# Plain queries transposed for their squares in a self attention, and a new order of its last phases

### What does this kernel compute?

```python
def rmsnorm(x, w):
    var = mean(x * x, axis=-1, keepdims=True)
    return w * (x * rsqrt(var + EPS))
q = (h @ Wq + bq).reshape(b, n, 32, 128)      # h = layernorm(x)
k = (h @ Wk + bk).reshape(b, n, 32, 128)
v = (h @ Wv + bv).reshape(b, n, 32, 128)
q, k = rmsnorm(q, gq), rmsnorm(k, gk)
attn = softmax(einsum("bhnd,bmhd->bhnm", q, k) / sqrt(128))
x = x + einsum("bhnm,bmhd->bnhd", attn, v).reshape(b, n, 4096) @ Wo + bo
x = x + cross_attention(layernorm(x), ctx)    # the next sublayer
```

### What was edited?

A query head leaves the projection bank once, with its bias, as plain values `q_plain`. High and low parts are split from there, TensorE transposes `q_plain` (four transposes a head), and ScalarE writes the squares over `q_plain`, from which VectorE reduces. The bank is still handed back by the step that makes the low part. The lists of all engines in a phase are reordered; the last two phases get lists of their own instead of slots in the ordinary one; and cross attention's start puts its first three query projections between the transposes of the second half's layer norm.

```diff
-                        q, _ = use(PROJ_USES, "q", h, st)
-                        pe.wait_ge(proj_free, q + 1 + RING)
+                        pe.wait_ge(q_ready, st.n * HPG + h + 1)
                         pe.wait_ge(turn_free, n + 1)
                         for c in range(CHUNKS):
-                            out, at = core.turn[bank][:, at_chunk(c)], at_chunk(c)
-                            pe.matmul(out, qT.lo[:, st.ring, h, at], ident_r[:], start=True, stop=False)
-                            last = pe.matmul(out, qT.hi[:, st.ring, h, at], ident_r[:], start=False, stop=True)
+                            last = pe.transpose(core.turn[bank][:, at_chunk(c)], q_plain[:, at_chunk(c)], core.ident[:])
...
+                def queries_out(st, h):
+                    if st.live:
+                        n, bank = use(PROJ_USES, "q", h, st)
+                        act.wait_ge(proj_ready, n + 1)
                         if st.n or h:
                             step, other = (st, 0) if h else (Step(st.n, 1), HPG - 1)
                             last, _ = use(TURN_USES, "q", other, step)
                             act.wait_ge(turn_free, last + 1 + RING)
-                        act.activation(sq_q[:], core.turn[bank], ACT.Square, scale=float(P) ** -0.5)\
+                        act.activation(q_plain[:], core.proj[bank], ACT.Identity, bias=bias_q[:, st.par, h:h + 1])\
+                            .then_inc(q_ready, 1)
+                def queries_hi(st, h):
+                        act.wait_ge(q_ready, st.n * HPG + h + 1)
+                        act.copy(qT.hi[:, st.ring, h, :], q_plain[:]).then_inc(q_hi_ready, 1)
+                def square_queries(st, h):
...
+                        act.activation(q_plain[:], core.turn[bank], ACT.Square, scale=float(P) ** -0.5)\
                             .then_inc(sq_q_ready, 1)
...
-                        dve.scalar_tensor_tensor(qT.lo[:, st.ring, h, :], core.proj[bank], bias_q[:, st.par, h:h + 1],
-                                                 qT.hi[:, st.ring, h, :].bitcast(F32), ALU.add, ALU.subtract)\
-                            .then_inc(proj_free, 1)
+                        dve.tensor_tensor(qT.lo[:, st.ring, h, :], q_plain[:], qT.hi[:, st.ring, h, :].bitcast(F32),
+                                          ALU.subtract).then_inc(proj_free, 1)
...
-            for n in range(1, STEPS + 2):
+            for n in range(1, STEPS):
...
                     weigh(cur, 0)
+                    turn_probs(cur, 3)
+                    keys_values(new, 2, 0)
                     scores(cur, 6)
-                    keys_values(new, 2, 0)
-                    turn_probs(cur, 3)
                     keys_values(new, 2, 1)
-                    turn_queries(new, 0)
...
                 project_keys(0)
                 norm.turn(pe, 4)
+                project_query(0, 0, 0, 0)
+                norm.turn(pe, 5)
+                project_query(0, 0, 1, 0)
+                norm.turn(pe, 6)
+                project_query(0, 1, 0, 0)
+                norm.turn(pe, 7)
+                turn_keys(0)
```

More of the change, by code:

```diff
@@ L377, in self_attention @@
         rms = sb("rms", [P, 2, HPG])
-        sq_q = sb("sq_q", [P, TOKENS])
-        bo = sq_q[:]
+        q_plain = sb("q_plain", [P, TOKENS])
         ss_q = sb("ss_q", [P, HPG, CHUNKS])
@@ L451, in self_attention @@
         at_batch = lambda b: slice(b * SEQ, (b + 1) * SEQ)
-        first = Step(0, 0)
-        AHEAD = [("kv", 0), ("kv", 1), ("ctx", 0), ("ctx", 1)] + [("q", i) for i in range(KC)]
+        first, late, last = Step(0, 0), Step(STEPS - 2, 0), Step(STEPS - 1, 0)
         def phases(phase):
-            for n in range(1, STEPS + 2):
+            for n in range(1, STEPS):
                 phase(Step(n, 0), Step(n, 1), Step(n, 2))
@@ L599, in phase @@
                     key_means(new, 0)
                     key_rms(new, 0)
+                    weights_lo(new, 0)
                     normalise(new, 0)
+                    weights_lo(new, 1)
+                    divide(cur, 2)
+                    out_weights_lo(new, 0)
+                    out_weights_lo(new, 1)
                     key_means(new, 1)
-                    divide(cur, 2)
-                    split_ahead(new, 1)
                     key_rms(new, 1)
                     normalise(new, 1)
+                    query_means(new, 0)
@@ L607, in phase @@
                     divide(cur, 3)
-                    split_ahead(new, 2)
-                    out_weights_lo(new, 1)
-                    weights_lo(new, 1)
                     divide(cur, 4)
-                    split_ahead(new, 3)
                     weights_lo(new, 2)
+                    weights_lo(new, 3)
                     divide(cur, 5)
[L615 to L618, removed]
+                    divide(cur, 6)
@@ L619, in phase @@
                     key_means(new, 2)
                     key_rms(new, 2)
+                    normalise(new, 2)
+                    query_rms(new, 0)
                     query_means(new, 1)
-                    normalise(new, 2)
+                    query_rms(new, 1)
                     key_means(new, 3)
                     key_rms(new, 3)
-                    divide(cur, 6)
-                    split_ahead(new, 5)
-                    query_rms(new, 1)
                     normalise(new, 3)
@@ L651, in _ @@
                 phases(phase)
-                for piece in range(6, 8):
-                    split_ahead(Step(STEPS, 0), piece)
+                divide(late, 7)
+                ahead.lower_kv(pool, 0, 0)
+                divide(last, 0)
+                divide(last, 1)
+                ahead.lower_kv(pool, 0, 1)
+                divide(last, 2)
+                divide(last, 3)
+                divide(last, 4)
+                following.scale(pool, 0)
+                divide(last, 5)
+                divide(last, 6)
+                ahead.lower_context(pool, 0)
+                divide(last, 7)
+                following.scale(pool, 1)
+                ahead.lower_context(pool, 1)
+                following.scale(pool, 2)
+                ahead.lower_q(pool, 0, 0, 0)
+                following.scale(pool, 3)
+                ahead.lower_q(pool, 0, 0, 1)
+                ahead.lower_q(pool, 0, 0, 2)
+                ahead.lower_q(pool, 0, 0, 3)
             @block.vector
@@ L708, in query_squares @@
                         dve.wait_ge(sq_q_ready, st.n * HPG + h + 1)
-                        dve.tensor_reduce(ss_q[:, h, :], sq_q[:].rearrange("p (c d) -> p c d", d=P), AX.X, ALU.add)\
+                        dve.tensor_reduce(ss_q[:, h, :], q_plain[:].rearrange("p (c d) -> p c d", d=P), AX.X, ALU.add)\
                             .then_inc(turn_free, 1)
@@ L771, in phase @@
                     row_max(cur, 0)
                     add_out(old, 1)
+                    keys_lo(cur, 2)
+                    row_max(cur, 1)
+                    scaled_max(cur, 0)
                     inverse(old, 7)
-                    scaled_max(cur, 0)
+                    scaled_max(cur, 1)
                     out_lo(old, 2)
-                    keys_lo(cur, 2)
+                    probs_lo(old, 6)
+                    inverse(cur, 0)
+                    keys_lo(cur, 3)
+                    row_max(cur, 2)
@@ L777, in phase @@
                     take_keys(new, 0)
-                    probs_lo(old, 6)
-                    next_lo(new, 0)
+                    probs_lo(old, 7)
+                    scaled_max(cur, 2)
                     values_lo(new, 0)
[L781 to L788, removed]
@@ L789, in phase @@
-                    row_max(cur, 2)
-                    scaled_max(cur, 2)
                     take_keys(new, 1)
                     values_lo(new, 1)
+                    inverse(cur, 1)
+                    key_sums(new, 0)
+                    out_lo(old, 3)
                     probs_lo(cur, 0)
-                    out_lo(old, 3)
-                    next_lo(new, 2)
+                    inverse(cur, 2)
                     row_max(cur, 3)
+                    scaled_max(cur, 3)
                     queries_lo(new, 0)
-                    scaled_max(cur, 3)
+                    row_max(cur, 4)
@@ L799, in phase @@
+                    inverse(cur, 3)
                     probs_lo(cur, 1)
                     add_out(old, 2)
-                    next_lo(new, 3)
-                    inverse(cur, 2)
-                    row_max(cur, 4)
+                    keys_lo(new, 0)
                     key_sums(new, 1)
+                    scaled_max(cur, 4)
+                    query_squares(new, 0)
                     add_out(old, 3)
+                    probs_lo(cur, 2)
                     row_max(cur, 5)
-                    scaled_max(cur, 4)
@@ L808, in phase @@
                     scaled_max(cur, 5)
[L809 to L813, removed]
                     keys_lo(new, 1)
-                    queries_lo(new, 1)
-                    next_statistics(new, 1)
                     probs_lo(cur, 3)
```

(298 more changed lines are left out.)

128 lines of the change are left out of this document (28 added, 100 removed).

### Where does the old version spend its time?

The page is one execution under the profiler, slowest core; times in us unless marked ns, Lnnn a source line. Parts: engine busy times, 40 slices in busy tenths (PEclk is TensorE's granted clock), DMA queues, the critical chain, the costliest instruction groups (busy, mean ns, idle before and its releaser), DMA issues. The chain is left out here.

```text
span 2430.3 us, 38064 instructions
## 1 busy us (share of the span) xinstructions
PE 2291.9 (94%) x13576; PEld 1934.8 (80%) x13576; DVE 1444.7 (59%) x3266; ACT 1178.0 (48%) x2795; POOL 1136.9 (47%) x1535
## 2 busy tenths in 40 slices
PE   6999999999999999978999999899989879999977
PEld 5888888888888888866888888668868878888856
DVE  5666666666666666655666666642246445666644
ACT  4555555555555555554545544320024435556531
POOL 6555555555555555454333443122146235446432
PEclk9999999999999999989999999899989889999988
DMA  3111111111111011011111110021033020000000
GB/s 105 35 38 38 38 38 38 38 38 38 38 38 31 15 33 45 28 35 63 44 44 43 43 44 16 10 77 52 0 95 97 2 68 30 14 17 14 1 31 35
DMA packets 88591, 94.08 MB, mean 39 GB/s; under 512 B 17776, under 2 KB 65008, under 8 KB 88432
## 3 DMA queue, kind: packets, MB, share of 16 engines
q1 hardware_dynamic: 88432, 91.99, 12.0%
HBM read 85.68 MB, written 6.29 MB: 38 GB/s over the span
## 5 line engine op out<-in xcount | busy, mean ns | idle before, releaser
L192 PE MATMUL quad<-weights_split,hT_hi 128*128 128x512 f32 x768 | 319.1, 416 | 8.5 <-DVE weights_split L840 7.2
L194 PE MATMUL quad<-weights_split,hT_hi 128*128 128x512 f32 x768 | 303.6, 395 | 0.0
L193 PE MATMUL quad<-weights_split,hT_lo 128*128 128x512 f32 x768 | 301.5, 393 | 0.0
L2033 POOL TENSOR_SCALAR latent_probs<-latent_probs,latent_rsum 128x320 f32<-128x320 f32 x128 | 137.3, 1084 | 168.8 <-DVE latent_rsum L2091 168.8
L540 POOL TENSOR_TENSOR self_probs<-self_probs,self_rsum 128x256 f32<-128x256 f32 x256 | 157.1, 614 | 117.1 <-DVE self_rsum L730 114.4
L929 ACT ACTIVATE self_probs<-quad,self_nmax,self_rms_q 128x256 f32<-128x256 f32 x256 | 144.9, 566 | 71.7 <-DVE self_nmax L723 70.0
L192 PEld LDWEIGHTS quad<-weights_split,hT_hi 128*128 128x128 f32 x768 | 145.3, 189 | 40.0 <-issue 11.8
L194 PEld LDWEIGHTS quad<-weights_split,hT_hi 128*128 128x128 f32 x768 | 144.9, 189 | 32.8
L737 DVE TENSOR_TENSOR self_probsT_lo<-turns,self_probsT_hi 128x256 fp32r<-128x256 f32 x256 | 108.0, 422 | 104.4 <-ACT self_probsT_hi L938 103.1
L560 POOL TENSOR_TENSOR weights_split<-weights_raw,weights_split 128x384 fp32r<-128x384 f32 x120 | 121.5, 1012 | 102.2 <-ACT weights_split L876 97.9
L193 PEld LDWEIGHTS quad<-weights_split,hT_lo 128*128 128x128 f32 x768 | 145.8, 190 | 21.3
(11 more groups left out here) (357 smaller groups left out, 7326.1 us busy)
## 6 DMA issues: line engine op xcount, KB each, us to landing
weights_raw<-in_L_attn_Wq_dram SPq DMA_DIRECT2D x16, 512.0 KB, 4.1
weights_raw<-in_L_attn_Wk_dram SPq DMA_DIRECT2D x16, 512.0 KB, 5.1
weights_raw<-in_L_attn_Wv_dram SPq DMA_DIRECT2D x16, 512.0 KB, 6.1
weights_raw<-in_L_attn_Wo_dram SPq DMA_DIRECT2D x16, 512.0 KB, 6.9
weights_raw<-in_L_xattn_q_dram SPq DMA_DIRECT2D x8, 1024.0 KB, 5.5
context_raw_o<-in_L_xattn_o_dram SPq DMA_DIRECT2D x8, 1024.0 KB, 5.3
experts_raw<-in_L_experts_dram SPq DMA_DIRECT2D x8, 1024.0 KB, 5.2
latent_raw<-in_L_xattn_q_dram SPq DMA_DIRECT2D x4, 768.0 KB, 4.8
```

What stands on the lines that cost most here:

```text
L192: pe.matmul(out, a_hi, b_lo, start=start, stop=False)
L193: pe.matmul(out, a_lo, b_hi, start=False, stop=False)
L194: return pe.matmul(out, a_hi, b_hi, start=False, stop=stop)
L2033: pool.tensor_scalar(row, row, rsum[:, j % 2, qc:qc + 1], None, ALU.mult)\
```

### What were the times without the change?

| what | value |
|---|---|
| median of three runs | 2436.02 us (2434.16 to 2439.42) |
| the profiled execution, its time | 2432.61 us |
| the profiled execution, its span | 2430.3 us |
| TensorE matmul busy | 2291.9 us (94%) |
| VectorE busy | 1444.7 us (59%) |
| ScalarE busy | 1178.0 us (48%) |
| GpSimd busy | 1136.9 us (47%) |
| mean granted clock | 0.969 |

### Faster or slower?

New time over old: 0.9871, so faster.

The changed kernel takes 2405.51 us (median of four runs, 2401.95 to 2407.96), against 2436.66 us for the kernel before (median of its four runs). The ratio is 0.9871, with a 95% interval of 0.9854 to 0.9888: faster by 31 us, or 1.3%. Its profiled execution took 2407.96 us, with a span of 2405.4 us.

What follows compares the result with a forecast made beforehand. The prediction took TensorE alone to bound self attention, where the change acts most. From 2436 us it took 29 us for cheaper query turns and 9 us for the seam, giving 2398 us, range 2384 to 2414.

Steps and rivals of the forecast that it cites:

- TensorE alone sets the time in the phases: Self attention: over 940 us TensorE is busy 939.35 us, so a microsecond off its list comes off the end.
- A phase was put at 29 us: Self attention: the phase length of 29 us, against which about 1.3 us per added ScalarE copy was set.
- A turn of a query head saves 0.42 to 0.50 us: Self attention, each of 64 turns: four plain transposes replace eight matmuls taking 0.85 us, saving 0.42 to 0.50 us.
- One more copy per head on ScalarE is off TensorE's path: Self attention phases: the added ScalarE copy costs about 1.3 us per head, but that engine has room.
- About 29 us from the phases: Self attention: 64 cheaper query turns save 27 to 32 us in all, say 29.
- as long as no new wait takes its place: Self attention: condition under which a microsecond off TensorE's list comes off the end.
- the case of the slower side: Phases: single `q_plain` and new order make TensorE wait 1.5 us each, 48 us lost, about 2446 us; slower's chance 0.04.
- about 9 us of the 21.5 us idle back, clock included: Seam, 1040 to 1110 us: earlier keys and query projections in the gaps return about 9 us of TensorE's idle time.

### Why the prediction came out as it did

The main cause of the gain is the cheaper turn of the queries. Put alone into the kernel before, it brought 2435.68 us down to 2408.06 us. The separate lists of the last phases brought 14.5 us in the trace (8.4 us between the medians with and without them), the new start of cross attention 3.5 us (not undone by itself), and one late hand-back in the new order of the ordinary phase took about 10 us away again: with that entry moved up, 2405.51 us became 2395.38 us. The whole went from 2436.66 to 2405.51 us where 2398 us was forecast. The sum was 7.5 us off, and two of its terms were off by more.

- TensorE alone sets the time in the phases, so time off its list comes off the end: this held. With the plain queries alone put into the kernel before, the phase fell from 32.30 us to 31.40 us in most phases (31.47 us in the mean), and the whole by 27.6 us, where 31 phases at 0.83 to 0.89 us give 26 to 28 us. (A phase was put at 29 us in the prediction; no term rests on that.)
- A turn of a query head saves 0.42 to 0.50 us: this held, at 0.45 us in most phases; the mean of 27 phases gives 0.41 us. One more copy per head on ScalarE is off TensorE's path: this held too, as TensorE's matmuls wait for 0.9 us in all in 27 phases with the plain queries alone.
- About 29 us from the phases, "as long as no new wait takes its place": this step failed. A new wait did take its place, and the phase lost only 0.55 us, about 17 us over 31 phases. The prediction looked for such a wait at the single query buffer and made it the case of the slower side. It was elsewhere: the reordered list of VectorE makes the low part of the first value chunk behind two operations that take 0.45 us, and the first query projection needs the bank that this step hands back. With that one entry moved up and the single buffer kept, the phase fell to 31.43 us and the whole to 2395.38 us, so the single buffer costs nothing that can be seen. The place of this entry can be read in VectorE's new list, which is not among the lines of the diff shown; the prediction did not follow it.
- From the seam between self attention and cross attention, "about 9 us of the 21.5 us idle back, clock included": this term was half of what came. The traces show 14.6 us at the end of self attention and 3.5 us at the start of cross attention. TensorE's idle time in the two stretches fell from 11.8 and 9.6 us to 3.7 and 6.3 us, so 11.4 us of idle time came back, not far from the forecast. The other 6.6 us are busy time, nearly all of it at the end of self attention (51.51 us before, 45.10 us after; two cheaper turns, about 0.9 us, are in that), where the mean granted clock rose from 0.89 to 1.00. The prediction named the clock and gave it no size of its own. With the ordinary list put back at the end, idle time and clock both came back: 63.26 us at a clock of 0.89 against 48.77 us at 1.00. Of these 14.5 us, 8.7 us are idle time and 5.8 us busy time (50.89 us in 266 matmuls against 45.10 us in 265, with the same cheaper turns in both).
- The two misses, 12 us too much and 9 us too little, nearly cancelled, and some microseconds were lost in stretches outside these terms (8.1 us between the profiles of the two kernels). That the total came within 8 us is in part luck, and says little on its parts.

Why the pause was easily overlooked is told by two rows. In the 27 phases of the changed kernel TensorE is busy for 856.10 of 857.10 us, and its matmuls show no wait; only the weight-load queue (the row of TensorE's weight loads) does, 28 times, 12.9 us in all. The matmuls usually start 0.23 us apart while their records last 0.39 us, so a start that is 0.20 us late leaves only 0.04 us without a record. The Trainium skill says of such a share, in Perfetto Trace Analysis, Identifying the Most-Contended Engine, that matmul busy share is not a good measure of closeness to roofline, as pipelined instructions look smaller in the trace. This case's trace agrees that the share is no such measure: a pause of 0.31 us in a phase left it at 99.9%.

A transpose's record is not its price either. The Trainium skill, TensorE: Matmul & The Clock Gate, Part 4: PE-mode transpose, gives about 275 ns for a 128x128 bf16 transpose in one kernel's context. This case's trace agrees on the record, 273 ns in the mean here, for four-byte values. But four of them take 0.35 us of TensorE's time to the next start and 0.09 us in the matmul behind, 0.11 us each. The sum had to use starts, and did.

What stays open is this. The stretches that the change does not touch differ between executions, behind the first weighted sum of cross attention from 1296 to 1303 us in five profiles with a mean granted clock of 0.95 in each, and why they do was not tried. In the profile of the changed kernel the granted clock was at the lower level for part of the first phases (0.83 from 60 to 70 us), and ahead of the 27 steady phases its trace is 3.7 us longer than that of the kernel with the ordinary list put back at the end, which has the same lists at the start and a clock of 1.00 in that stretch. Why the clock fell in one and not in the other is not shown.

### What carries over to other kernels?

When a list of work is reordered around a bank that two engines pass to and fro, look for the step that hands the bank back, and put it ahead of work that no engine needs as soon; here one entry was worth 10 us of the 28 us that the idea itself brought. Test a saving in start-to-start distances and then in the length of a steady phase: if the phase fell by less than the saving, there is a new wait, even when the engine looks fully busy. Measure a new order apart from the idea that it comes with: here the phase was 31.43 us at best with the new order, and 31.40 us in most phases with the old one. In a drained tail, give the last iterations an order of their own, and count what the clock gives back there as well as the idle time.

### What did the runs show of the hardware?

At the end of self attention the clock gave back about two thirds of what the idle time did: between the ordinary list and the separate lists, with the same work in both, TensorE's busy time fell by 5.8 us and its idle time by 8.7 us, while the mean granted clock rose from 0.89 to 1.00. In the kernel before, the stretch of 63.34 us with 11.8 us idle had a mean granted clock of 0.89, and the matmuls of 512 columns at the lower level lasted 0.63 us where 0.39 us is usual; with 3.7 us idle the clock was 1.00 throughout. Two such matmuls of the kernel before, first at the lower and then at the higher level:

```profile
1065.84 0.63 PE L194 MATMUL quad<-self_wo_hi,self_outT_hi 128*128 128x512 f32 x1
1068.94 0.40 PE L194 MATMUL quad<-self_wo_hi,self_outT_hi 128*128 128x512 f32 x1
```

A late weight load showed here as a matmul that is late with hardly any idle time of its own: starts 0.43 and 0.34 us apart, where 0.23 us is usual, and a wait only in the weight-load queue's rows.
